# An attention and mixture-of-experts layer: expert numbers loaded at other places in the instruction streams

**Trace summary.** How to read it: one execution, slowest core, us unless ns; L and a number is a source line. 1 busy time by engine, 2 the same in 40 slices (tenths; PEclk the granted TensorE clock), 3 DMA queues, 4 the chain that set the end, 5 groups by cost and what they waited for, 6 DMA issues and landing times.

```text
span 1122.0 us, 27841 instructions
## 1 busy us (share of the span) xinstructions
PE 1003.1 (89%) x7478; PEld 791.6 (71%) x7479; DVE 806.3 (72%) x2622; ACT 737.2 (66%) x1859; POOL 746.7 (67%) x677
## 2 busy tenths in 40 slices
PE   7899898989989898888689899999999999999972
PEld 4546464555555554457688899999999999999962
DVE  8786878686868687747666676777676776767596
ACT  3567676766656565665455577887777787878635
POOL 4224468786868688776463577777777777777476
PEclk8899999999989999979899999999999999999986
DMA  6534354545445455445586987777777777778793
GB/s 187 167 96 114 100 140 165 165 150 156 143 155 165 138 164 182 140 169 182 193 255 185 226 152 126 128 129 130 128 126 126 128 129 129 127 128 181 167 380 134
DMA packets 134404, 176.26 MB, mean 157 GB/s; under 512 B 19328, under 2 KB 111536, under 8 KB 134064
## 3 DMA queue, kind: packets, MB, share of 16 engines
q1 hardware_dynamic: 88016, 105.83, 31.4%
q0 software_dynamic: 39024, 54.29, 27.3%
q10 hardware_dynamic: 7280, 15.11, 4.3%
HBM read 73.68 MB, written 78.17 MB: 135 GB/s over the span
## 4 chain that ended last, share of the span: by engine, by line
PE 66%; DVE 15%; issue 7%; ACT 6%; DMA 3%; another core or an unknown queue 1%; POOL 1%; SPq 0%; ACTq 0%; POOLq 0%; DVEq 0%
PE psum L1099 17%; PE psum L828 9%; PE psum L1126 6%; PE psum L861 5%; PE psum L873 5%; PE psum L842 4%; PE psum L1129 4%; PE psum L1082 4%; DVE rowmax L1586 3%; ACT probs L1206 2%; PE psum L1112 2%; PE psum L1113 2%; PE psum L848 2%; DMA z_d<-y_sb,tokens 1%
## 5 line engine op out<-in xcount | busy, mean ns | idle before, releaser
L1206 ACT ACTIVATE probs<-psum 128x512 f32<-128x512 f32 (+2 forms) x384 | 187.5, 532 | 132.9 <-PE psum L861 115.7
L1586 DVE TENSOR_REDUCE rowmax<-psum 128x1 f32<-128x512 f32 (+3 forms) x352 | 213.7, 634 | 77.0 <-PE psum L848 70.6
L2141 POOL DMA_INDIRECT xs_d<-x1p,index x192 | 201.2, 1048 | 66.5 <-issue 41.2
L1099 PE MATMUL psum<-we_hi_lo,xb_hi 128*128 x828 | 207.5, 333 | 12.9 <-issue 8.7
L1936 DVE TENSOR_TENSOR hb<-psum,hb 128x176 f32<-128x176 f32 x207 | 70.7, 341 | 114.7 <-ACT hb L1383 79.5
L1099 PEld LDWEIGHTS psum<-we_hi_lo,xb_hi 128*128 128x128 f32 x828 | 136.9, 188 | 21.3 <-issue 19.7
L2053 POOL TENSOR_SCALAR_AFFINE_SELECT probs<-probs 128x512 f32<-128x512 f32 x128 | 86.9, 679 | 97.1 <-ACT probs L1206 94.9
L861 PE MATMUL psum<-stack_q,stack_k 99*128 99x256 bf16 (+3 forms) x512 | 121.9, 312 | 27.3 <-ACT probs L1206 19.7
L2213 POOL DMA_INDIRECT x_d<-y_sb,tokens x69 | 107.6, 1560 | 54.9 <-issue 30.6
L2213 POOL DMA_INDIRECT z_d<-y_sb,tokens x69 | 107.4, 1557 | 52.5 <-ACT y_sb L1402 32.3
L842 PE MATMUL psum<-stack_k,stack_q 96*128 96x256 bf16 (+3 forms) x512 | 131.5, 315 | 8.9 <-issue 3.4
(11 more groups left out here) (227 smaller groups left out, 2570.0 us busy)
## 6 DMA issues: line engine op xcount, KB each, us to landing
xb<-xs_d SPq DMA_DIRECT2D x207, 138.0 KB
stack_q<-q_h SPq DMA_DIRECT2D x48, 128.0 KB
stack_k<-k_h SPq DMA_DIRECT2D x45, 128.0 KB
w_raw<-in_we SPq DMA_DIRECT2D x9, 608.0 KB
xT_raw<-in_xT SPq DMA_DIRECT2D x9, 512.0 KB
stack_q<-q_m SPq DMA_DIRECT2D x32, 128.0 KB
stack_k<-k_m SPq DMA_DIRECT2D x32, 128.0 KB
x_res<-in_x SPq DMA_DIRECT2D x8, 512.0 KB
```

What stands on the lines that cost most here:

```text
L1099: last = nc.tensor.matmul(uv, (xb_hi, xb_lo)[a][k % 2][:, d, :], w_flat[:, bass.ds(at + b * W_COLS + d * UP, UP)], start=False, stop=d == ...
L1206: nc.scalar.activation(probs[kt][:, heads[0]:heads[0] + n, :], st[f % ST_BANKS][:, 0:n * width].rearrange("p (h t) -> p h t", h=n), ACT.Ex ...
L1586: nc.vector.reduce_max(rowmax[gpar][:, heads[0]:heads[0] + n, qt], src, AX.X).then_inc(sm_free, 1)
L2141: nc.gpsimd.indirect_dma_start(out=xs_d[:, :], out_offset=bass.IndirectOffsetOnAxis(ap=index[tp][:, n:n + 1], axis=0), in_=x1p[tp][:, n // ...
```

**Old kernel.**

| what | value |
|---|---|
| time, median of 3 runs | 1115.15 us (1114.23 to 1125.84) |
| profiled execution: its own time, span | 1123.75 us, 1122.0 us |
| busy share of the span: PE, DVE, ACT, POOL | 89%, 72%, 66%, 67% |
| from 820 to 880 us: PE, DVE, ACT, POOL busy | 58.28, 42.00, 47.53, 43.63 us of 60 |
| granted TensorE clock in that stretch | 1.00 |
| up products (L1099) from 700 to 1050 us, idle before them | 11.0 us, of which "issue" 7.6 us |

**Computes.**

```python
# x: (8, 512, 256); E = 16 experts, D = 256, H = 176, TOP_K = 6
xf = x.reshape(-1, 256)
probs = softmax(xf @ gate_w.T)
_, idx = top_k(probs + gate_b, 6)
cw = ...                                  # (tokens, E): weight of each expert, 0 where not chosen
for W1, B1, W2, B2, W3, B3, c in experts:
    h = silu(xf @ W1.T + B1) * (xf @ W3.T + B3)
    y = y + c[:, None] * (h @ W2.T + B2)
z = silu(xf @ ws1.T + bs1) * (xf @ ws3.T + bs3) @ ws2.T + bs2
out = layernorm(x + y + z)
```

**Change tried.** TensorE: the loads of four numbers that stood ahead of the up products of blocks 2 and 6 of a turn stand behind them. The load at the start of a turn is dropped from the third turn on; instead, at block 10 of each turn but the first, the first four numbers of the next turn are loaded behind the up products, multiplied into offsets, and moved into four registers that last over the turn. ScalarE: three loads of four numbers, at blocks 0, 4 and 8 ahead of the silu, become one load of twelve at block 0, ahead of the weighing.

```diff
@@ -1135,20 +1135,35 @@
                 earlier = [] if first else [nc.snap(r, min_val=0, max_val=W_E * (E - 1)) for r in two_before]
                 experts, ats = [], []
 
+                def numbers(q):
+                    return nc.values_load_multi_w_load_instructions(
+                        expert_nos[0:1, bass.ds(j0 + q, 4)], engines=[mybir.EngineType.PE], min_val=0,
+                        max_val=E - 1, skip_runtime_bounds_check_because="an expert's number")[1]
+
+                def places(es):
+                    return [nc.snap(e * W_E, min_val=0, max_val=W_E * (E - 1)) for e in es]
+
                 def load_experts(q):
-                    experts.extend(nc.values_load_multi_w_load_instructions(
-                        expert_nos[0:1, bass.ds(j0 + q, 4)], engines=[mybir.EngineType.PE], min_val=0,
-                        max_val=E - 1, skip_runtime_bounds_check_because="an expert's number")[1])
-                    ats.extend(nc.snap(e * W_E, min_val=0, max_val=W_E * (E - 1)) for e in experts[q:])
-
-                load_experts(0)
+                    experts.extend(numbers(q))
+                    ats.extend(places(experts[q:]))
+
+                carried = not (isinstance(j0, int) and j0 < ON_PE)
+                if carried:
+                    experts, ats = 4 * [None], 4 * [None]
+                else:
+                    load_experts(0)
                 count = blocks_of(last)
                 for k in range(count):
-                    if k % 4 == 2 and k + 2 < count:
-                        load_experts(k + 2)
+                    if carried and k < 4:
+                        ats[k] = nc.snap(next_four[k], min_val=0, max_val=W_E * (E - 1))
                     if not isinstance(j0, int) and k == LATE_CHECK:
                         pe.wait_ge(late_w_lo, 2 * LATE_W)
                     block_up(j0, k, experts[k], ats[k], first)
+                    if k % 4 == 2 and k + 2 < count:
+                        load_experts(k + 2)
+                    if k == UNROLL - 2 and not first:
+                        for r, at in zip(next_four, places(numbers(UNROLL))):
+                            nc.regs_mov(r, at)
                     if not (first and k < 1):
                         block_hT(*moved(j0, k - 1), first)
                     if not (last and k >= count - 2):
@@ -1171,6 +1186,7 @@
 
             expert_nos = tables[:, 2:4, :].rearrange("o q j -> o (q j)")
             pe.wait_ge(bias_step, 8)
+            next_four = [nc.alloc_registers(f"next_four{n}", engines=[mybir.EngineType.PE]) for n in range(4)]
             two_before = [nc.alloc_registers(f"two_before{n}", engines=[mybir.EngineType.PE]) for n in range(2)]
             pe.wait_ge(tables_loaded, 64)
             pe.wait_ge(wt_lo, W_FRONT)
@@ -1446,19 +1462,18 @@
             def blocks(j0, adds, first, last):
                 seeds = [k for k in range(blocks_of(last))
                          if not (isinstance(j0, int) and not ON_PE <= j0 + k + 2 < BLOCKS)]
-                experts = {}
+                experts = []
                 for k in range(blocks_of(last)):
-                    if k in seeds and k not in experts:
-                        group = k - k % 4
-                        loaded = nc.values_load_multi_w_load_instructions(
-                            expert_nos[0:1, bass.ds(j0 + group + 2, 4)], engines=[mybir.EngineType.Activation], min_val=0,
-                            max_val=E - 1, skip_runtime_bounds_check_because="an expert's number")[1]
-                        experts.update({group + n: r for n, r in enumerate(loaded)})
                     block_silu(j0, k, first)
                     if not (first and k < 1):
                         high_h(*moved(j0, k - 1), first)
                     if not (last and k >= LAST_BLOCKS - 2):
                         high_x(*moved(j0, k + 2), first)
+                    if k in seeds and not experts:
+                        experts = [None] * k + list(nc.values_load_multi_w_load_instructions(
+                            expert_nos[0:1, bass.ds(j0 + k + 2, UNROLL - k)], engines=[mybir.EngineType.Activation],
+                            min_val=0, max_val=E - 1,
+                            skip_runtime_bounds_check_because="an expert's number")[1])
                     if not (first and k < 2):
                         weigh_before(j0, adds, k - 2, first)
                     if k in seeds:
```

**After the run.** New time over old: 1.0167, so slower.

The kernel got slower: 1141.19 us median (1128.95 to 1152.03) against 1119.03 for the kernel before in the same comparison; the ratio is 1.0167, 95% interval 1.0115 to 1.0219. The profiled execution of the changed kernel took 1143.88 us. Between the eight traces used here the first up product starts anywhere from 590 to 610 us, so the turns of the traces say more than one span does.

What follows compares the result with a forecast made beforehand. The prediction took TensorE to bound the kernel while the expert blocks run. It counted 1.0 us saved in each of 15 turns, 15 us in all, with ScalarE's larger load nearly all hidden, giving 1100 us, range 1091 to 1112.

Steps and rivals of the forecast that it cites:

- TensorE is the bound, and the loads of numbers in its stream cost some 1.6 us per turn: Expert blocks: TensorE busy 97%; a turn takes 25.69 us against 24.1 undisturbed, 1.6 us lost around products behind expert-number loads.
- The branch at the turn's start is mostly covered once the load is gone: Turn's start: loss 0.4 us above block 6's, taken for the loop's branch; queued down products should cover most of that.
- 1.0 us saved per turn: TensorE's turns: 1.0 us saved in each of 15 turns, the first two waiting for other things; 15 us in all.
- the load behind block 2: TensorE, block 2: behind the up products six more matmuls lie over the load, so the loss there should go.
- Four numbers cost ScalarE 0.39 us, so twelve at most 1.2: ScalarE, load of twelve: at most 1.2 us, nearly all hidden by 1.0 us between block 2's seed and its product.
- Slower only if the twelve cost well over 1.2 us; about 1118 us then: ScalarE's load makes seeds late, TensorE waits over 1 us at block 2 each turn; about 1118 us; slower by over 1%: 0.06.

**Why the prediction was wrong.**

The main cause: the load of twelve numbers holds ScalarE's stream for 3.0 us, once in every turn of twelve blocks, and the bias seed of the turn's third block (block 2), which stands behind it in the same stream, reaches TensorE 1.6 to 1.9 us too late (1.1 in the loop's first turn). With ScalarE's part of the change alone the kernel was 1.83% slower and TensorE waited 1.4 to 1.8 us there in every turn of the loop; with TensorE's part alone it was 1.06% faster and never waited for a seed.

- **TensorE is the bound, and the loads of numbers in its stream cost some 1.6 us per turn.** Right. With the loads behind the up products and the turn's first four carried, and ScalarE as before, no up product between 700 and 1000 us had idle time before it (9.8 us before the change), and a turn fell from 25.58 to 24.79 us.
- **The branch at the turn's start is mostly covered once the load is gone.** Right: in the changed kernel the first up product of a turn starts 2.00 to 2.02 us behind that of the block before it, against 2.60 to 2.96 before the change (turns of the hardware loop).
- **1.0 us saved per turn.** A little too much: TensorE's part alone saved 25.58 - 24.79 = 0.79 us. The forecast took the load behind block 2 as covered; it still makes the next block 0.5 us late (2.51 us instead of 2.01).
- **Four numbers cost ScalarE 0.39 us, so twelve at most 1.2, and the 1.0 us between the end of block 2's seed and its up products hides nearly all of it.** This is the step that failed. By the loads' own records, a load of four took 0.92 us in the kernel before and the load of twelve 3.04 us in the changed one (medians). Three times 0.92 is already 2.8: scaling by three was sound, the price it started from was not. The idle time ahead of the weighing tells the same: 0.93 us with four numbers, 1.28 with six and 2.88 with twelve, where the gap without a load is about 0.17: (2.88 - 0.17) / 12 = 0.23 us per number. Against the 1.0 us to spare, six numbers left a wait of 0.19 us and twelve one of 1.79. The Trainium skill, page "Runtime: NRT & Kernel Launch", section "Instruction fetch mechanics", puts a register load at about 200 ns per register even in bulk. ScalarE's loads of four and of twelve, of numbers that lie in SBUF, come out close to it (0.23 and 0.25 us per number); TensorE's loads of four do not, with a median of 0.33 to 0.34 us in six of the eight traces, 0.08 per number.
- **Why 0.39 us was no price.** It was the idle time that was left in front of the silu. In the kernel before, the two ScalarE instructions ahead of that load (weighing and seed) were these:

```profile
819.17 0.47 ACT L1402 ACTIVATE y_sb<-psum,combine 128x256 f32<-128x256 f32 x1 [0.24 <-PE psum L1129]
819.54 0.46 ACT L1197 ACTIVATE psum<-bias_tab 128x352 f32 x1
```

The record of the load itself, from the view of its line (duration in ns, then start):

```profile
L1453 ACTq TENSOR_LOAD <-tables x1: 911/911/911, 819.4 to 819.4; - x1
```

The load ran from 819.38 to 820.29 us, and the silu behind it began at 820.39. Until 820.00 the weighing and the seed were still running beside the load; the idle time showed only its end.

- **Slower only if the twelve cost well over 1.2 us; about 1118 us then.** It went that way, but further: the forecast took a wait of more than 1 us per turn, which measured 1.6 to 1.9, and had no term for the clock. Over the 14 turns of the loop the changed kernel took 379.0 us (651.62 to 1030.64) and the one before 358.4 (656.53 to 1014.92), 20.6 us more, where the medians differ by 22. Eight of these turns ran at full clock and took 26.52 us on average, 0.92 us more than the 25.60 before, which over 14 turns is 12.8 us: what TensorE's part saves is more than eaten up by the wait and by the block behind it, which starts 0.5 us late as with TensorE's part alone. In the six others TensorE ran on at a lower granted clock after having waited (0.71 over 6 us in one of them), which made each about 1.3 us longer, 7.8 us in all.

That the adds landed too late, as the profile's label for ScalarE's gap says, is not the cause: the same gap stood under the same label with TensorE as slow as before, was gone with ScalarE's old loads and a faster TensorE, and is filled by the load's own record.

How far the loads on TensorE are covered depends on how far its instruction stream is ahead of its array when the load begins, and a late seed takes that lead. With ScalarE's loads split into three fours ahead of the weighing, the loads behind blocks 2, 6 and 10 began 0.40 to 0.47 us ahead of the block's last up matmul and cost 0.2 to 0.4 us each; a block later they began 0.60 and 0.66 us ahead and still cost 0.3 (blocks 3 and 7); moved to blocks 0, 4 and 8, those at 4 and 8, two blocks behind a late seed, began 0.99 and 1.04 us ahead and cost nothing, and that kernel was 1.36% faster than the one before. Why the load at block 0 still cost 0.3 to 0.5 us there, with its seed in time, stays open.

**What to carry to other kernels.**

Price a register load by its own record (on ScalarE here 0.92 us for four numbers, 3.04 for twelve) and not by the idle time it leaves in front of the next instruction, which shows only what the engine's running work did not cover. The load merged from three into one saved nothing here; it put all of it into one place. So compare its full length with the slack at that place (1.0 us here), and split it where it doesn't fit. When a gap's label names an event that need not be waited for, look for an instruction in the stream that the profile does not count as busy: the view of its line tells when it ran and for how long.

**What the runs showed of the hardware that was not expected.**

- On ScalarE a register load of twelve numbers took 2.85 and 3.04 us in two kernels and one of four 0.91 to 1.19 (medians by kernel and place), but six took 1.52 us at block 0 and 0.92 at block 6. So the time grows with the count, but not in strict proportion; why the two sixes differ was not tried. On TensorE four took 0.33 to 0.68 us (medians by kernel and place).
- After waits of 1.6 to 1.9 us TensorE's granted clock fell in some turns and not in others: 0.71 over the 6 us behind one wait of 1.79 us, and 1.00 behind one of 1.62. With waits of at most 0.32 us there it stayed at 1.00 through all 14 turns of the loop.
- TensorE's loads of four numbers cost 0 to 0.5 us by where they stand, with the same instruction: nothing where they began 0.76 us or more ahead of the block's last up matmul, 0.2 to 0.5 us where they began 0.38 to 0.66 us ahead (the load just in front of the loop's branch not counted).
